# Integer feed-forward: the down products, residual and norm in the block of the gating

### What does this kernel compute?

```python
def act_qdq(x):
    qmax = 2.0 ** (ACT_BITS - 1) - 1.0
    scale = jnp.maximum(jnp.max(jnp.abs(x)) / qmax, 1e-12)
    return jnp.clip(jnp.round(x / scale), -qmax - 1.0, qmax) * scale
...
x = act_qdq(x)
up = act_qdq(x @ lpbq_dequant(w_up).T)
gate = act_qdq(x @ lpbq_dequant(w_gate).T)
sig = fixed_qdq_u16(jax.nn.sigmoid(gate))
gate = act_qdq(gate * sig)
o = act_qdq(gate * up)
return o @ lpbq_dequant(w_down).T
...
x = x + jnp.tanh(g_ffn[2]) * _L2_ffn_ref(_layernorm(x, axis=-1), ...)
```

### Which lines change?

The down part's programs move behind those of the gating in the same block. Its buffers `a`, `h` and `hT` become views of `sig` and of the first four tiles of `up`; its PSUM banks become halves of `ps`. ScalarE waits for a new semaphore, `out_scaled`. The filler products are 14 in place of 28, and wait for product 31 (counted over both passes) in place of product 28. The bodies of the moved functions are as they were in `int_down`, which is gone.

```diff
@@ stage_int_ffn
-    tg = core.tg[:, 6:7]
...
-        int_gate_first(nc, core, ins, wT, scal, magic, gate, up, tern)
-        int_down(nc, core, tg, wdT, scal, magic, gate)
+        int_gate_first(nc, core, ins, wT, wdT, scal, magic, gate, up, tern)
@@ int_gate_first
-    WARM = 28
-    WARM_AT = TILES - 4
+    WARM = 14
...
+        norm = Norm(core, st)
+        FT = FF // P
+        a, h = sig, up[:, 0:2, :]
+        hT = up[:, 2:4, :].rearrange("p b (f n) -> p b f n", n=P)
...
+        ps_h, ps_o = ([ps[n][:, j * 512:(j + 1) * 512] for j in range(2)] for n in range(2))
+        out_scaled = st.sem("out_scaled")
...
@@ tensor
-            pe.wait_ge(product, TILES + WARM_AT)
+            pe.wait_ge(product, 2 * TILES - 1)
             for _ in range(WARM):
                 nc.tensor.matmul(idle[:, 0:P], core.ident[:, :], core.ident[:, :], start=True, stop=True)
+
+            def turn_h(t, par):
...
+            def down(t, par):
...
+            schedule(pe, TILES, ((2, turn_h), (3, down)))
@@ scalar
+            def scale_h(t, par):
...
+            def copy_h(t, par):
...
+            act.wait_ge(out_scaled, 1)
+            schedule(act, TILES, ((0, scale_h), (2, copy_h)))
@@ vector
-            nc.vector.tensor_scalar(scal[:, 13:14], scal[:, 15:16], scal[:, 11:12], None, ALU.mult)
-            nc.vector.tensor_scalar(scal[:, 16:17], scal[:, 12:13], core.tg[:, 6:7], None, ALU.mult)
+            nc.vector.tensor_scalar(scal[:, 13:14], scal[:, 15:16], scal[:, 11:12], None, ALU.mult).then_inc(out_scaled, 1)
+            link(nc.vector.tensor_scalar(scal[:, 16:17], scal[:, 12:13], core.tg[:, 6:7], None, ALU.mult))
+
+            def cut_h(t, par):
...
+            def leave(t, par):
...
+            schedule(dve, TILES, ((1, cut_h), (3, leave), (4, lambda t, par: norm.vector_apply(dve, t, par))))
@@ gpsimd
+            norm.gpsimd_all(pool)
```

More of the change, by code:

```diff
@@ L2354, in stage_int_ffn, with int_gate_first @@
         tern = keep.sb("tern", [P, 3, core.next_weights.bit_wdT.shape[1] * D], BF16)
-        int_gate_first(nc, core, ins, wT, scal, magic, gate, up, tern)
-        int_down(nc, core, tg, wdT, scal, magic, gate)
-def int_gate_first(nc, core, ins, wT, scal, magic, gate, up, tern):
+        int_gate_first(nc, core, ins, wT, wdT, scal, magic, gate, up, tern)
+def int_gate_first(nc, core, ins, wT, wdT, scal, magic, gate, up, tern):
     next_w = core.next_weights
@@ L2389, in int_gate_first @@
         idle = st.ps("idle", [P, 512])
+        ps_h, ps_o = ([ps[n][:, j * 512:(j + 1) * 512] for j in range(2)] for n in range(2))
+        out_scaled = st.sem("out_scaled")
+        a_ready, h_ready, h_ps, hT_ready, out_ps, x_done = (st.sem(n) for n in (
+            "a_ready", "h_ready", "h_ps", "hT_ready", "out_ps", "x_done"))
         xsteps, x_max, x_row, x_one, x_all = (st.sem(n) for n in ("xsteps", "x_max", "x_row", "x_one", "x_all"))
@@ L2469, in _ @@
                 turn_next(t)
-            pe.wait_ge(product, TILES + WARM_AT)
+            pe.wait_ge(product, 2 * TILES - 1)
             for _ in range(WARM):
                 nc.tensor.matmul(idle[:, 0:P], core.ident[:, :], core.ident[:, :], start=True, stop=True)
+            def turn_h(t, par):
+                pe.wait_ge(h_ready, t + 1)
+                if not isinstance(t, int) or t >= 1:
+                    pe.wait_ge(hT_ready, 2 * t)
+                for c in range(2):
+                    for j in range(3):
+                        f = 3 * c + j
+                        last = nc.tensor.transpose(ps_h[c][:, j * P:(j + 1) * P], h[:, par, f * P:(f + 1) * P],
+                                                   core.ident[:, :])
+                    last.then_inc(h_ps, 1)
+            def down(t, par):
+                if later(t):
+                    pe.wait_ge(x_done, t - 1)
+                for c in range(2):
+                    pe.wait_ge(hT_ready, 2 * t + c + 1)
+                    for j in range(3):
+                        f = 3 * c + j
+                        last = nc.tensor.matmul(ps_o[par][:, 0:D], hT[:, par, f, :], wdT[:, f, :],
+                                                start=(f == 0), stop=(f == FT - 1))
+                last.then_inc(out_ps, 1)
+            schedule(pe, TILES, ((2, turn_h), (3, down)))
         @block.scalar
@@ L2543, in _ @@
                 up_integers(t)
+            def scale_h(t, par):
+                if later(t):
+                    act.wait_ge(h_ready, t - 1)
+                nc.scalar.activation(a[:, par, :], gate[:, t, :], ACT.Identity, scale=scal[:, 13:14],
+                                     bias=magic[:, :]).then_inc(a_ready, 1)
+            def copy_h(t, par):
+                for c in range(2):
+                    act.wait_ge(h_ps, 2 * t + c + 1)
+                    if later(t):
+                        act.wait_ge(out_ps, t - 1)
+                    nc.scalar.activation(hT[:, par, 3 * c:3 * c + 3, :].rearrange("p k n -> p (k n)"),
+                                         ps_h[c][:, 0:3 * P], ACT.Copy).then_inc(hT_ready, 1)
+            act.wait_ge(out_scaled, 1)
+            schedule(act, TILES, ((0, scale_h), (2, copy_h)))
         @block.vector
@@ L2673, in _ @@
             link(nc.vector.reciprocal(scal[:, 15:16], scal[:, 12:13]))
-            nc.vector.tensor_scalar(scal[:, 13:14], scal[:, 15:16], scal[:, 11:12], None, ALU.mult)
-            nc.vector.tensor_scalar(scal[:, 16:17], scal[:, 12:13], core.tg[:, 6:7], None, ALU.mult)
+            nc.vector.tensor_scalar(scal[:, 13:14], scal[:, 15:16], scal[:, 11:12], None, ALU.mult).then_inc(out_scaled, 1)
+            link(nc.vector.tensor_scalar(scal[:, 16:17], scal[:, 12:13], core.tg[:, 6:7], None, ALU.mult))
+            def cut_h(t, par):
+                dve.wait_ge(a_ready, t + 1)
+                if later(t):
+                    dve.wait_ge(h_ps, 2 * (t - 1))
+                nc.vector.tensor_scalar(h[:, par, :], a[:, par, :], MAGIC, QMAX, ALU.subtract, ALU.min
+                                        ).then_inc(h_ready, 1)
+            def leave(t, par):
+                dve.wait_ge(out_ps, t + 1)
+                residual(nc, dve, core, scal[:, 16:17], ps_o[par][:, 0:D], t, x_done)
+                norm.vector_stats(dve, t, par, x_done)
+            schedule(dve, TILES, ((1, cut_h), (3, leave), (4, lambda t, par: norm.vector_apply(dve, t, par))))
         @block.gpsimd
@@ L2686, in _ @@
                                                ).then_inc(reached, 1)
[L2689 to L2764, removed]
```

### Where does the old version spend its time?

How to read it: one execution, slowest core, us unless ns; L and a number is a source line. 1 busy time by engine, 2 the same in 40 slices (tenths; PEclk the granted TensorE clock), 3 DMA queues, 4 the chain that set the end, 5 groups by cost and what they waited for, 6 DMA issues and landing times. The chain is left out here.

```text
span 2050.0 us, 38861 instructions
## 1 busy us (share of the span) xinstructions
PE 1873.8 (91%) x13707; PEld 1516.2 (74%) x13708; DVE 1263.3 (62%) x4621; ACT 828.6 (40%) x2246; POOL 274.3 (13%) x498
## 2 busy tenths in 40 slices
PE   8899998999998999999999988997992989999978
PEld 6567766677666988999999978776552867777745
DVE  7868867877874361111111135677787539999988
ACT  3433335655653111111111101775486424444468
POOL 2001112000001070000000044432000330000022
PEclk9999999999998999999999999899995989999989
DMA  6211111111113622222222011210100031111100
GB/s 227 88 54 52 47 47 73 67 59 42 42 42 93 214 78 87 85 84 87 85 86 84 26 57 36 58 47 13 58 1 0 1 105 35 36 37 39 23 11 32
DMA packets 106724, 124.98 MB, mean 61 GB/s; under 512 B 36160, under 2 KB 85832, under 8 KB 104776
## 3 DMA queue, kind: packets, MB, share of 16 engines
q1 hardware_dynamic: 95704, 107.64, 15.8%
q0 software_dynamic: 3072, 8.39, 1.3%
q10 hardware_dynamic: 7792, 6.95, 1.0%
HBM read 86.39 MB, written 36.63 MB: 60 GB/s over the span
## 5 line engine op out<-in xcount | busy, mean ns | idle before, releaser
L1803 DVE TENSOR_TENSOR me_h<-me_sg,me_ps_u 128x512 f32<-128x512 f32 x106 | 72.6, 687 | 284.8 <-PE me_ps_u L1614 263.5
L1755 ACT ACTIVATE me_sg<-me_ps_g 128x512 f32<-128x512 f32 x106 | 63.3, 597 | 383.8 <-PE me_ps_g L1614 332.1
L1276 ACT ACTIVATE ca_e<-ca_scored,ca_neg_max 128x256 f32<-128x256 f32 x256 | 127.2, 499 | 109.2 <-DVE ca_neg_max L1335 109.2
L1614 PE MATMUL me_ps_g<-me_x_turned,me_w 128*128 128x128 f32 x1184 | 144.3, 275 | 1.9 <-issue 1.9
L1614 PE MATMUL me_ps_u<-me_x_turned,me_w 128*128 128x128 f32 x1184 | 144.3, 275 | 0.0
L1614 PEld LDWEIGHTS me_ps_g<-me_x_turned,me_w 128*128 128x128 f32 x1184 | 140.7, 192 | 4.2 <-issue 2.3
L1622 PE MATMUL me_ps_y<-me_w,me_h 128*128 128x256 f32 x592 | 140.0, 379 | 0.0
L1614 PEld LDWEIGHTS me_ps_u<-me_x_turned,me_w 128*128 128x128 f32 x1184 | 138.2, 192 | 0.0
L2979 ACT ACTIVATE sc_y_all<-ss_v 128x16 f32<-128x16 f32 x256 | 60.9, 238 | 156.4 <-DVE ss_v L3042 156.3
L1622 PEld LDWEIGHTS me_ps_y<-me_w,me_h 128*128 128x128 f32 x592 | 106.8, 190 | 11.4
L1335 DVE CUSTOM_DVE_ANT_0 ca_scored<-ca_main,ca_mask_add 128x256 f32<-128x256 f32 x256 | 92.9, 419 | 20.9 <-PE ca_main L1219 20.9
(11 more groups left out here) (451 smaller groups left out, 4358.0 us busy)
## 6 DMA issues: line engine op xcount, KB each, us to landing
me_w<-in_L_ffn_w_e SPq DMA_DIRECT2D x24, 1024.0 KB, 8.0
ca_k_list<-kv_out SPq DMA_DIRECT2D x28, 256.0 KB, 2.3
ca_v_list<-kv_out SPq DMA_DIRECT2D x28, 256.0 KB, 2.3
sk_gb<-scan_g_band SPq DMA_DIRECT2D x14, 512.0 KB, 3.7
moe_x_list<-me_zeros SPq DMA_DIRECT2D x1, 5248.0 KB, 21.4
me_x_tile<-moe_x_list SPq DMA_DIRECT2D x38, 128.0 KB, 2.0
moe_y_list<-me_y ACTq DMA_DIRECT2D x37, 128.0 KB, 1.7
ca_kT<-ca_k_list SPq DMA_DIRECT2D x4, 1024.0 KB, 4.9
```

The costliest lines, as they stand in the source:

```text
L1276: nc.scalar.activation(e[:, g % 3, e_, it, :], scored[:, g % 2, e_, it, :], ACT.Exp, scale=-1.0, bias=neg_max[:, g % 2, n:n + 1], accum_ou ...
L1614: last = nc.tensor.matmul(ps[:, j * P:(j + 1) * P], w[:, n, kt, f:f + P], x[:, kt, :], start=(kt == 0), stop=(kt == KD - 1))
L1755: nc.scalar.activation(sg[:, c, :], ps_g[c][:, :], ACT.Silu).then_inc(done, 1)
L1803: nc.vector.tensor_tensor(h[:, c, :, :].rearrange("p j n -> p (j n)"), sg[:, c, :], ps_u[c][:, :], ALU.mult).then_inc(done[c], 1)
```

### What were the times without the change?

| | us |
|---|---|
| median of 3 runs | 2054.12 |
| lowest and highest | 2052.06, 2055.12 |
| profiled execution, its own time | 2051.71 |
| its span in the profile | 2050.0 |
| TensorE busy in the span | 1873.8 |
| VectorE busy | 1263.3 |
| ScalarE busy | 828.6 |
| GpSimd busy | 274.3 |

### What happened to the run time?

About level: a run takes 0.16% less time than it did.

| | us |
|---|---|
| before, median of 20 runs | 2055.57 (2049.70 to 2062.77) |
| changed, median of 20 runs | 2052.14 (2048.22 to 2054.20) |
| ratio, 95% interval | 0.9984 (0.9976 to 0.9991) |
| profiled execution of the changed kernel, its span | 2052.5 |

The changed kernel is 3.4 us faster, 0.16%. Its profiled span is nevertheless 2.5 us longer than that of before. The difference arises ahead of the change: the first instruction of the gating stage (VectorE's `ig_xmax`) starts at 1432.7 us in the profile before and at 1439.7 in the one after, 7.0 us later, so that the rest of the changed program is shorter and not longer. So the two traces are compared from a mark inside the stage: the start of the instruction that writes the last scale the down part needs, 1579.97 before and 1586.30 after.

The account below looks back on a forecast made before the run. The kernel at the change was taken as a chain of engines handing over to each other, with TensorE bounding the loop after about two tiles. Seam 1.0 plus clock 1.5 made 2.5 us less: 2051.5 us, range 2048.8 to 2054.0.

Parts of the forecast that it names:

- The stop between the blocks: Block end between gating and down part: without it ScalarE starts behind the scale itself, 1.0 us less, all on the path.
- The fillers were expected to end: TensorE before the down part: 14 fillers start at 1575.73, end near 1581, about 1 us before the first transposes.
- The clock's term: TensorE's first down tiles at 2.4 GHz: products save 2.2 us, transposes about 0.7; half of the 2.9 counted, 1.5.
- the upper case: First down tiles: clock at 2.4 GHz and staying there, which with the seam saves 3.9 us.
- The strongest way to a slower result: First down tiles: 14 fillers don't raise the clock, two or three more slow tiles at 2.2 us each; 2056 us; slower: 0.05.

Follow-up runs that it names:

- the second comparison: The changed kernel once more, unedited, against the kernel before: 2048.11 against 2052.07 us, ratio 0.9980 (0.9971 to 0.9990).

### Why was the prediction right in direction and near in time, and short in one term?

The forecast was 2051.5 us and a gain of 2.5 us, which was less than the 0.2% that it took as the bound between faster and the same. Measured were 2052.14 us and 3.4 us (ratio 0.9984, interval 0.9976 to 0.9991). That the time itself came within 0.64 us is in part luck: the forecast stood on 2054.12 us for the kernel before, whose median over 20 runs was 2055.57, and this 1.45 us and the larger gain partly cancel.

The main cause of the outcome is that TensorE does its first down work at 2.4 GHz instead of 1.2. The 12 instructions of the first tile's six down products took 4.90 us before and 2.75 after, and a second execution of each kernel showed 4.95 and 2.76. With the transposes ahead of them the clock is worth 2.9 us up to the first residual. Over the 18 us from the first down work on, the granted clock was 0.76 of 2.4 GHz before and 1.00 after. The stop at which all engines met between the two blocks is gone, which adds 1.0 us. It also let the filler products, which only keep TensorE busy, run past the last scale without holding anyone up.

- The stop between the blocks was put at 1.0 us, all on the path. That was right: the time from the start of the scale's write to ScalarE's start went from 1.24 us to 0.25, and was 0.25 in all four traces of a joined block.
- The fillers were expected to end about 1 us ahead of the first transposes. They ended 0.87 us ahead (0.35 us in a second execution), with the clock up at 2.4 GHz.
- The clock's term was sized at half of 2.9 us, since the clock "may fall again before the products". This is the step that failed. It did not fall: transposes and waits up to the products gave 0.75 us and the products 2.15, the whole 2.9. With the stop that is 3.9 us to the first residual, the upper case that the prediction had itself worked out. TensorE's idle times there were 0.88 and 1.14 us. Halving for a fear that no row priced cost 1.4 us of the sum.
- Not foreseen: 0.24 us are given back at the end of the stage, where the way from the last norm's start to the next stage takes 1.40 us instead of 1.16, in all four traces of a joined block. That joined blocks have more semaphores to clear at once is a guess; it wasn't tried. The sum is 3.89 - 0.24 = 3.65 us, which is 0.9982 of 2055 us, inside both measured intervals (the second comparison gave 0.9980, 0.9971 to 0.9990).
- The strongest way to a slower result, that 14 fillers would not raise the clock, did not occur, but the margin was narrow: the clock rose 4.1 us behind the fillers' start in one execution and 5.1 us in the other, 1.2 and 0.7 us ahead of their end.

The two halves of the change do not add up one by one. The new fillers are 14 products started behind product 31 of the gating, the old ones 28 started behind product 28. With the new fillers in the two old blocks the stretch to the next stage, counted from the start of the instruction that writes the last scale, was 0.4 us longer (63.18 us against 62.8): the fillers end behind the scale and hold all engines at the stop for 1.0 us, and in the 2.58 us of idle time that follows the clock falls all the same. With 14 fillers started a tile earlier in the two blocks nobody was held up, but the clock fell behind the first transposes, and the stretch stayed at 62.80 us. The joined block with the old fillers made it 1.85 us shorter (60.93), and only both together 3.65. So the joining lets fillers run past the scale, and puts the down work close enough behind them. Fillers in two blocks that end at another moment, between these two, were not tried.

Two things stay open. The first is a part of the gain of the joined block with old or with no fillers. The stop's 1.0 us less the 0.24 us given back explains 0.76 of the 1.85 us. The other 1.1 us come from the clock, which rose 5.5 and 5.3 us behind the start of the first transposes there, against 7.8 and 8.0 us in the two traces of the kernel before and 6.7 us in two blocks with the new fillers. TensorE's waits don't explain it: it had been idle for 3.52 us ahead of the first transposes in one of the joined kernels and for 44.51 us in the other, and from these transposes to the first products it took 3.50 to 3.52 us in all five. So this part can't be put down to the joining, and may be chance.

The second is that the whole-program times of two of the edited kernels do not follow their traces. The joined block with the old fillers took 2051.57 us against 2050.81 (ratio 1.0006, 0.9997 to 1.0015), where its trace would make 0.9991, outside the interval. The two blocks with the new fillers took 2053.03 us (ratio 1.0010, 1.0001 to 1.0020), 2.2 us more, of which the stretch shows 0.4. What takes 2 us elsewhere was not found. Over eight traces the gating stage began anywhere between 1429.3 and 1439.7 us, and the program behind the changed stage took between 405.7 and 410.8 us, so a gain of 2 us is at the edge of what whole-program times can show here. The agreement of 3.65 us in the trace with 3.4 and 4.0 us in the two comparisons of the changed kernel has to be read with this in mind.

### What carries over to other kernels?

Look at where fillers end against the first real work, and not only at how many there are. Here fillers that ended 0.87 and 0.35 us ahead of it kept the clock up. Those that ended 2.58 us or more ahead did not carry it to the first products, and 28 fillers that ended 3.52 us ahead were worth as much as none (9.30 and 9.27 us to the first residual). Fillers ahead of a stop at which all engines meet either ended too soon or held everyone up. So when a block boundary lies in such a wait, try joining the blocks and moving the fillers together: by whole-program times, either alone would have been thrown away here. For a change worth a few microseconds in a long program, measure it in the trace from a mark just ahead of it, since two profiled spans here differed by 2.5 us in the wrong direction.

### What did the runs show of the hardware that was not expected?

The length of TensorE's idle time alone does not tell when the clock falls. Before, TensorE stopped at 1578.37 and the granted clock was 0.50 from about 1580.5, 2.1 us later. With the new fillers in two blocks it stopped at 1581.35 and the fall came near 1583.7, 2.4 us later. With the fillers a tile earlier it stopped at 1578.60, was idle for 3.97 us, still ran six transposes at 2.4 GHz, and the clock fell near 1583.8, 5.2 us behind the fillers' end. The rise moves as well, and in one and the same kernel: 4.1 us behind the fillers' start in one execution of the changed kernel (from 1582.11 to near 1586.2) and 5.1 us in the other (from 1576.96 to near 1582.1). The Trainium skill (TensorE: Matmul & The Clock Gate, Part 1, "What's actually happening") has it that "the default state is throttled, and activity releases the throttle"; these traces agree, as the clock of 0.50 stood whenever TensorE had waited through the gating pass, and rose each time under fillers or down work. In the kernel with the fillers a tile earlier the six transposes, 0.87 us of work behind 3.97 us without any, did not hold it.
